# Gate and up projections of a gated MLP as Strassen's seven block products over pairs of batches

**Profile.** One profiled execution on the slowest core, in us unless ns is written; L12 is line 12 of the kernel. 1 busy time (PEld: TensorE's weight loads), 2 busy tenths in 40 slices (PEclk: granted clock), 3 DMA queues, 4 the chain that ended last, 5 costly groups with the idle time before them and its releaser, 6 DMA issues.

```text
span 844.6 us, 10684 instructions
## 1 busy us (share of the span) xinstructions
PE 805.6 (95%) x3609; PEld 641.3 (76%) x3609; DVE 421.4 (50%) x652; ACT 282.4 (33%) x453; POOL 372.2 (44%) x288
## 2 busy tenths in 40 slices
PE   6898999999998889899999999999999999999997
PEld 3674786786786668688888888888888888888885
DVE  5767573774676655444424434434334334433333
ACT  3646655654655334422112212212212112212111
POOL 4437427627628636733433344325423522542232
PEclk9998999999999999999999999999999999999999
DMA  8764313412726274102001101101101200000112
GB/s 239 164 158 142 109 51 110 153 50 73 196 48 191 80 184 115 26 26 37 13 26 27 24 25 25 25 25 25 25 25 16 34 9 16 0 0 1 50 62 88
DMA packets 134458, 56.85 MB, mean 67 GB/s; under 512 B 113036, under 2 KB 115088, under 8 KB 134424
## 3 DMA queue, kind: packets, MB, share of 16 engines
q1 hardware_dynamic: 117912, 52.22, 23.5%
q10 hardware_dynamic: 16512, 4.19, 2.2%
HBM read 43.79 MB, written 12.60 MB: 67 GB/s over the span
## 4 chain that ended last, share of the span: by engine, by line
PE 80%; DVE 5%; POOL 4%; ACT 4%; issue 3%; DMA 2%; SPq 0%; ACTq 0%; POOLq 0%; DVEq 0%
PE bank L540 25%; PE bank L542 25%; PE bank L541 25%; POOL h_lo L1502 2%; PE bank L648 1%; ACT val L862 1%; POOL xt L1519 1%; DMA gb_bc<-g_scratch 1%; PE bank L676 1%; DVE val L1166 1%; DVE inv L1180 1%; DMA wm<-in_L_wmod_dram 1%; POOL f_lo L1486 1%; POOL xt L374 1%; ACT lin L878 0%
## 5 line engine op out<-in xcount | busy, mean ns | idle before, releaser
L381 POOL TENSOR_TENSOR x1res<-x1res,ot 128x512 f32<-128x512 f32 x126 | 163.2, 1295 | 204.4 <-DVE ot L1413 193.8
L540 PE MATMUL bank<-h_hi,f_hi 128*128 128x512 f32 x512 | 201.6, 394 | 2.7 <-POOL h_lo L1502 1.4
L542 PE MATMUL bank<-h_hi,f_lo 128*128 128x512 f32 x512 | 200.9, 392 | 0.0
L541 PE MATMUL bank<-h_lo,f_hi 128*128 128x512 f32 x512 | 200.7, 392 | 0.0
L1413 DVE TENSOR_TENSOR ot<-bank,gb_bc 128x512 f32<-128x512 f32 x128 | 87.9, 691 | 97.2 <-POOL x1res L381 59.8
L1427 DVE TENSOR_TENSOR hid<-bank,gate 128x512 f32<-128x512 f32 x64 | 44.2, 691 | 169.0 <-PE bank L542 162.7
L1052 ACT ACTIVATE gate<-bank 128x512 f32<-128x512 f32 x64 | 38.3, 598 | 235.4 <-PE bank L542 235.4
L540 PEld LDWEIGHTS bank<-h_hi,f_hi 128*128 128x128 f32 x512 | 96.1, 188 | 25.9 <-POOL h_lo L1502 2.6
L542 PEld LDWEIGHTS bank<-h_hi,f_lo 128*128 128x128 f32 x512 | 96.1, 188 | 21.7
L541 PEld LDWEIGHTS bank<-h_lo,f_hi 128*128 128x128 f32 x512 | 96.2, 188 | 21.4
L1057 ACT ACTIVATE hd_hi<-hid 128x512 fp32r<-128x512 f32 x64 | 40.5, 632 | 188.2 <-DVE hid L1427 188.2
(11 more groups left out here) (175 smaller groups left out, 1164.6 us busy)
## 6 DMA issues: line engine op xcount, KB each, us to landing
fraw<-in_L_ffn_W_dram SPq DMA_DIRECT2D x256, 32.0 KB, 1.8
wmx<-in_L_wmod_dram SPq DMA_DIRECT2D x4, 1024.0 KB, 5.6
c_raw<-in_L_ffn_W_dram SPq DMA_DIRECT2D x16, 256.0 KB
xt<-_attn_hidden_states_dram SPq DMA_DIRECT2D x16, 256.0 KB, 2.9
w_hadamard_scratch<-c_out ACTq DMA_DIRECT2D x8, 512.0 KB, 4.4
x_scratch<-xt SPq DMA_DIRECT2D x16, 256.0 KB, 3.0
f2raw<-w_hadamard_scratch SPq DMA_DIRECT2D x8, 512.0 KB, 3.7
x1res<-x_scratch SPq DMA_DIRECT2D x4, 1024.0 KB, 7.6
```

What stands on the lines that cost most here:

```text
L381: eng.tensor_tensor(xr, xr, ot[:, t % 2, :], ALU.add).then_inc(added, 1)
L540: nc.tensor.matmul(o, l_hi, r_hi, start=first, stop=False)
L541: nc.tensor.matmul(o, l_hi, r_lo, start=False, stop=False)
L542: return nc.tensor.matmul(o, l_lo, r_hi, start=False, stop=last)
```

**Starting point.**

| | before |
|---|---|
| median of 3 runs | 845.27 us (844.02 to 846.23) |
| the profiled execution: its time, its span | 846.28 us, 844.6 us |
| TensorE matmuls | 805.6 us busy (95%), 3,609 |
| VectorE | 421.4 us busy (50%), 652 |
| ScalarE | 282.4 us busy (33%), 453 |
| GpSimd | 372.2 us busy (44%), 288 |
| chain that ended last | PE 80%, DVE 5%, POOL 4%, ACT 4% |

**Task.**

```python
B, S, D, H = (4, 512, 512, 2048)
x = x + ga * _L0_attn_ref(h, ...)
h = _layernorm(x, axis=-1) * (1 + cb) + sb
up_gate = jnp.einsum('bsd,hd->bsh', h, W1)
up_lin = jnp.einsum('bsd,hd->bsh', h, W3)
hidden = jax.nn.silu(up_gate) * up_lin
hidden = fwht(hidden)                      # along the 2048 hidden channels
x = x + gb * jnp.einsum('bsh,dh->bsd', hidden, W2)
```

**Change tried.** The weights W1 and W3 of a group of 256 hidden channels, each cut into two halves of the depth, form a matrix of 2 by 2 blocks; the modulated inputs of two batches, cut in the same halves, form another. The 2 by 2 by 2 block products are done in Strassen's (Winograd's) way: seven products of sums of blocks, in place of eight. The sums of the input blocks and their splits (seven high and seven low operands) are made once for each pair of batches. The sums of the weight blocks and their splits are made once for each unit of one group and one pair, in 15 preparations (the group at the change of pair is kept); each preparation also makes the group's part of W2 again. ScalarE copies the first product out of PSUM and VectorE forms the four results with seven additions (each for two blocks of 128 hidden channels). The output tiles are added up in SBUF over the eight groups of a pair, by VectorE, and gb and x1 are applied once, in the last unit of a pair. The second layer norm is done for batches 0 and 1 in the last attention stage, and for batches 2 and 3 tile by tile in units 1 to 4.

```diff
--- before.py
+++ after.py
...
+        HT = KT // 2
...
+        aw_hi = [[put(f"aw_hi{i}_{n}", [P, HT, GH], F32R, r_aw[i][n]) for n in range(NP)] for i in range(2)]
+        aw_lo = [[put(f"aw_lo{i}_{n}", [P, HT, GH], F32R, r_aw[i][n] + AW) for n in range(NP)] for i in range(2)]
+        bx_hi = [put(f"bx_hi{n}", [P, HT, S], F32R, r_bx[n]) for n in range(NP)]
+        bx_lo = [put(f"bx_lo{n}", [P, HT, S], F32R, r_bx[n] + XW) for n in range(NP)]
+        stage = put("stage", [P, 2, KT, S], F32, r_kv)
...
+        UNITS = 2 * NG
+        B_ORDER = (0, 1, 3, 2, 4, 5, 6)
+        PRODUCTS = ((0, 0), (0, 1), (1, 0), (1, 1), (2, 0), (2, 1), (3, 0), (3, 1), (5, 0), (5, 1), (4, 0), (4, 1), (6, 0), (6, 1))
+        COMBINED = (("c11", 0), ("c11", 1), ("u2", 0), ("u2", 1), ("u4", 0), ("u4", 1), ("c12", 0), ("c12", 1),
+                    ("c22", 0), ("u3", 0), ("c22", 1), ("u3", 1), ("c21", 0), ("c21", 1))
+        GATED = (("g0", 0), ("g0", 1), ("g1", 0), ("g1", 1))
+        HIDDEN = ((1, 0), (1, 1), (0, 0), (0, 1))
+        def after(order, u, key):
+            return len(order) * u + (order.index(key) + 1)
+        def product_bank(n, i):
+            return bank[PRODUCTS.index((n, i)) % 4]
...
+        def prep_of(u):
+            return u if u < NG else u - 1
+        def group_of(q):
+            return q if q < NG else UNITS - 2 - q
+        def prep_in(u):
+            if u in (NG - 1, UNITS - 1):
+                return None
+            return u + 1 if u < NG else u
+        def pair_batch(u, j):
+            return 2 * (u // NG) + j
...
+        def a_source(q, n):
+            sa, sb = a_sums(q)
+            return (ftr[0][:, 0:HT, :], ftr[0][:, HT:KT, :], ftr[1][:, 0:HT, :], sa[:, :, :], sb[:, :, :],
+                    ftr[0][:, 0:HT, :], ftr[1][:, HT:KT, :])[n]
...
+        def b_source(p, n):
+            return (quarter(0, 0), quarter(0, 1), t2_tile(p), quarter(0, 0), quarter(1, 0), quarter(1, 1), quarter(0, 1))[n]
...
+            def product(slot, n, i):
+                o = product_bank(n, i)[:, :]
+                hs = slice(i * P, (i + 1) * P)
+                for kt in range(HT):
+                    mm = three(o, aw_hi[slot][n][:, kt, hs], aw_lo[slot][n][:, kt, hs], bx_hi[n][:, kt, :], bx_lo[n][:, kt, :], kt == 0, kt == HT - 1)
+                mm.then_inc(product_done, 1)
+            def unit(u, q, slot, pair_start=None, tiles=None):
+                free_after = {(2, 0): ("s1", 0), (2, 1): ("s1", 1), (3, 0): ("c11", 0), (3, 1): ("c11", 1), (5, 0): ("u2", 0), (5, 1): ("u2", 1),
+                              (4, 0): ("u4", 0), (4, 1): ("u4", 1), (6, 0): ("c12", 0), (6, 1): ("c12", 1)}
+                for n, i in PRODUCTS:
+                    if i == 0:
+                        pe.wait_ge(a_lo, NP * q + n + 1)
...
+                    if n == 0:
+                        if isinstance(u, int) and u == 0:
+                            pe.wait_ge(ot_ready, NB * TT - 1 + i)
...
+                            pe.wait_ge(combined, len(COMBINED) * u - 1 + i)
...
+                    elif n == 1:
+                        pe.wait_ge(f2_lo_done, 2 * q + i + 1)
+                    elif n == 2:
+                        pe.wait_ge(copied, 2 * u + i + 1)
+                    else:
+                        pe.wait_ge(combined, after(COMBINED, u, free_after[(n, i)]))
+                    product(slot, n, i)
+            def outputs(u, j, last=False):
+                order = [(i, t) for i in range(GB) for t in range(TT)]
+                if last:
+                    order = [(i, t) for t in range(TT) for i in range(GB)]
+                seen = set()
+                for i, t in order:
+                    if i not in seen:
+                        seen.add(i)
+                        pe.wait_ge(hid_lo, 4 * u + (2 - 2 * j) + i + 1)
+                    if i == 0:
+                        if not (isinstance(u, int) and u == 0 and j == 1):
+                            pe.wait_ge(out_evac, 8 * u - 4 * j + t + 1)
+                    ts = slice(t * P, (t + 1) * P)
+                    mm = three(out_ps[t][:, :], hd_hi[j][:, i, ts], hd_lo[j][:, i, ts], f2_hi[:, i, :], f2_lo[:, i, :], i == 0, i == GB - 1)
+                    if i == GB - 1:
+                        mm.then_inc(out_full, 1)
...
+            def ffn(u, q, slot, pair_start=None, after_tiles=False, transposed=False, more=True, last=False):
+                unit(u, q, slot, pair_start, 2 * u - 2 if after_tiles else None)
+                outputs(u, 1)
+                if transposed:
+                    tile_transposes(u)
+                outputs(u, 0, last)
+                if more:
+                    hadamard2(q + 1)
+            ffn(0, 0, 0, pair_start=0)
+            ffn(1, 1, 1, transposed=True)
+            for u in range(2, TT + 1):
+                ffn(u, u, u % 2, after_tiles=True, transposed=True)
...
-            def ffn(g, par, b, more):
-                n = (g * NB + b) * GB
...
-                for i in range(GB):
-                    hs = slice(i * P, (i + 1) * P)
-                    for o, f_h, f_l, used, full in ((gate_ps, f1_hi, f1_lo, gate_used, gate_full), (up_ps, f3_hi, f3_lo, up_used, up_full)):
-                        pe.wait_ge(used, n + i + 1)
...
-                        for kt in range(KT):
-                            mm = three(o[:, :], f_h[par][:, kt, hs], f_l[par][:, kt, hs], h2_hi[b][:, kt, :], h2_lo[b][:, kt, :], kt == 0, kt == KT - 1)
-                        mm.then_inc(full, 1)
...
-                for i in range(GB):
-                    pe.wait_ge(hid_lo, n + i + 2)
-                    for t in range(TT):
-                        if i == 0:
-                            pe.wait_ge(contrib, (g * NB + b) * TT + t + 1)
-                        ts = slice(t * P, (t + 1) * P)
-                        mm = three(out_ps[t][:, :], hd_hi[:, i, ts], hd_lo[:, i, ts], f2_hi[:, i, :], f2_lo[:, i, :], i == 0, i == GB - 1)
-                        if i == GB - 1:
-                            mm.then_inc(out_full, 1)
...
+                def copy(i):
+                    act.wait_ge(product_done, after(PRODUCTS, u, (0, i)))
+                    nc.scalar.activation(s1[i][:, :], product_bank(0, i)[:, :], ACT.Copy).then_inc(copied, 1)
...
+                if u and prep_of(u) != prep_of(u - 1):
+                    weight2_to_hi(prep_of(u))
                 for i in range(GB):
+                    if u >= 1:
+                        act.wait_ge(multiplied, after(HIDDEN, u - 1, (0, i)))
+                    copy(i)
+                prepare(0, 1)
+                operands(0, 1)
+                silu_0(0)
+                silu_0(1)
+                if q is not None:
+                    weight2_raw_hi(q)
+                prepare(2)
+                operands(3)
+                silu_1(0)
+                prepare(3)
+                silu_1(1)
+                prepare(4)
+                operands(2)
+                hidden_hi(u, 1, 0)
+                hidden_hi(u, 1, 1)
+                hidden_hi(u, 0, 0)
+                hidden_hi(u, 0, 1)
+                prepare(5, 6)
+                operands(4, 5, 6)
+                if 1 <= u <= TT:
+                    for n in range(2 * u - 2, 2 * u):
+                        tile_modulate(n)
...
+            def weight_tr(q, which):
+                dve.wait_ge(ld_f[which], 16 * KT * NQ * (q + 1))
+                if q >= 1:
+                    dve.wait_ge(a_lo, NP * q)
...
+                nc.vector.transpose(ftr[which][:, :, :], (fraw if q else fraw_first)[which][:, :, :]).then_inc(f_tr, 1)
...
+                def combine(name, n, i, dst, src):
+                    dve.wait_ge(product_done, after(PRODUCTS, u, (n, i)))
+                    nc.vector.tensor_tensor(dst[i][:, :], product_bank(n, i)[:, :], src[i][:, :], ALU.add).then_inc(combined, 1)
...
+                def u4_sum(i):
+                    if u == 0 and i == 1:
+                        dve.wait_ge(xob_ready, NB * TT)
+                    dve.wait_ge(combined, after(COMBINED, u, ("u2", i)))
+                    combine("u4", 3, i, u4, u2)
+                def c12(i):
+                    dve.wait_ge(gated, after(GATED, u, ("g0", i)))
+                    dve.wait_ge(combined, after(COMBINED, u, ("u4", i)))
+                    combine("c12", 5, i, g1, u4)
+                def c22(i):
+                    combine("c22", 4, i, u4, u4)
+                def u3_sum(i):
+                    combine("u3", 4, i, u2, u2)
...
+                def hidden(j, i):
+                    dve.wait_ge(gated, after(GATED, u, ("g1" if j else "g0", i)))
+                    dve.wait_ge(combined, after(COMBINED, u, ("c22" if j else "c21", i)))
+                    tile, gate = (u4[i], g1[i]) if j else (u2[i], s1[i])
+                    nc.vector.tensor_tensor(tile[:, :], tile[:, :], gate[:, :], ALU.mult).then_inc(multiplied, 1)
+                def hidden_lo(j, i):
+                    dve.wait_ge(hid_hi, after(HIDDEN, u, (j, i)))
```

(176 more changed lines are left out.)

647 lines of the change are left out of this document (380 added, 267 removed).

**Outcome.** New time over old: 1.047, so slower.

The changed kernel takes 885.08 us (median of 4 runs, 884.37 to 886.28) against 844.72 us of the kernel before in the same comparison: 1.047 times as long, with a 95% interval of 1.046 to 1.048. The forecast was 838 us, faster.

What follows compares the result with a forecast made beforehand. The prediction took TensorE as the limit, with some stalls from DVE's order: 845.3 - 37.5 (matmuls) + 16 (plain stalls) + 4 (layer norm) + 5 (change of pair) + 5 (start and end) = 837.8; predicted 838 us, 822 to 857.

Steps and rivals of the forecast that it cites:

- isn't last: POOL (GpSimd) in a unit: about 17 us of work, at 1.3 us for 512 columns, so not the last to finish.
- the prediction had 30: Added losses: plain-unit stalls 16 us, layer norm 4, change of pair 5, start and end together 5.
- Fewer matmuls: Gate and up projections on TensorE: 192 matmuls go (44 us), 28 Hadamard matmuls return (6.4 us), net 37.5 us off.
- The stall in a plain unit: TensorE waits about 1.1 us a unit for DVE to empty the first output bank; 16 us over the plain units.
- The rival in the prediction: POOL's denser work slows DVE's SBUF operations: stall 3 us or more in 16 units, attention loss, 858 us; slower overall 0.26.
- The layer norm in units 1 to 4: Layer norm work in units 1 to 4 adds perhaps 4 us to the kernel.
- The change of pair: Moving to the second pair of batches, with its operand sums, adds 5 us.
- The start: More preparation in the last attention stage, where TensorE already rests 3.1 of 20 us; with the end, 5 us.
- the 837.8 of the sum: Whole kernel: 845.3 - 37.5 + 16 + 4 + 5 + 5 = 837.8 us.

**Why the prediction was wrong.**

**The main cause, and the step that failed.** The kernel took 885.1 us and not 838. The prediction charged nothing for GpSimd: it found that GpSimd has 17 us of work in a unit (one group of 256 hidden channels for one pair of batches, some 31 us of matmuls) and "isn't last", and it priced VectorE's operations as they are when undisturbed. That step failed. GpSimd's work in a unit is 17.2 us, and TensorE waits for none of it in the MLP; but VectorE's operations with two inputs in SBUF, and its normalisation of tiles, stood still while GpSimd worked, and they now lie in the chain that feeds TensorE. Holding GpSimd's last four operations of each unit back until VectorE had made the hidden blocks, which adds a wait and takes nothing away, brought 885.1 down to 850.0 us. That is 35.1 of the 47 us by which the forecast was missed. In units 1 to 6 the products with two inputs in SBUF fell from 1,428 to 732 ns on average and the normalisation from 1,495 to 542, while the sums that read PSUM stayed at 681 and 682; where the stages got 35.8 us shorter, VectorE was busy 34.8 us less. With the stores of x1 issued ahead of the weight loads as well, the kernel took 837.65 us.

Where the time lies, as what each stage takes beyond its matmuls at 0.229 us each, in us of the profiled executions:

| stage | changed kernel | GpSimd held back |
|---|---|---|
| later start of the MLP than before | 6.5 | 7.4 |
| unit 0 | 24.2 | 24.1 |
| units 1 to 4 (with layer norm) | 24.8 | 4.9 |
| eight plain units (without layer norm or change of pair) | 17.1 | 1.2 |
| units 7 and 8 (change to the second pair of batches) | 16.0 | 15.8 |
| last unit | 6.5 | 8.1 |
| sum | 95.1 | 61.5 |

The kernel before lost 19.7 us in its own MLP (553.7 us, 2,332 matmuls), so 75.4 us are new where the prediction had 30.

**Fewer matmuls.** The prediction took 192 matmuls off and put 28 back, 37.5 us at 0.229 us each. That was right: the three groups of gate and up matmuls have 448 each in place of 512, and once GpSimd is held back a plain unit of 136 matmuls takes 31.3 us, against 31.1 forecast for the matmuls alone.

**The stall in a plain unit.** The prediction gave VectorE's own order a stall of 1.1 us in each unit, at the first output bank, 16 us in all. Measured were 2.2 us (33.3 - 31.1), and none of it is the order's own: with GpSimd held back and the same order, TensorE does not rest in six such units. Nor is it mainly at the output banks: of the 13.4 us that TensorE waited in the eight plain units, 10.0 were for the low parts of the hidden blocks. It came from collisions such as one product of 2.71 us in place of 0.68, behind a GpSimd operation of 2.40 us. What matters is at which moment GpSimd runs beside VectorE, not whether its results come in time. The forecast stall itself came of adding up durations, 0.7 us for each operation in a row. (Its 25.7 us counts 15 operations, the emptying of the bank among them; 14 end at 24.9. And 25.7 less 24.75 is 0.95 and not 1.1.) Two operations of 0.69 us that follow each other take 1.28 together, so they start 0.60 apart, and 15 of them from 15.1 us end at an estimated 24.2, before TensorE needs the bank at 24.75.

The rival in the prediction named the right mechanism: GpSimd slows VectorE's SBUF operations, 3 us or more in each of 16 units, 858 us. A plain unit lost less than it said, 2.2 us beyond its matmuls; units 1 to 4 lost 6.2 each, and unit 0 and the change of pair much more, so its total was too small.

**The layer norm in units 1 to 4.** Forecast 4 us beyond the plain stall. Measured 37.3 us for a unit against 33.3 for a plain one, 16 us for the four. With GpSimd held back it is 32.4 against 31.3, that is 4.4 us, and there TensorE hardly rests, so these are the 32 transposes that it makes of the tiles. With GpSimd free to run, the lower parts of the weights ran just when VectorE normalised the tiles: that operation took 1,495 ns in place of 542, and TensorE waited 9.4 us for it in the four units.

**The change of pair.** Forecast 5 us. Units 7 and 8, where the operands of the second pair are made, took 77.4 us, 10.8 more than two plain units and 16.0 more than their matmuls; of the 16.0, 9.7 are TensorE's rest, and the others for the most part matmuls at a lower clock (granted 0.93). On top of GpSimd held back and the stores first (837.65 us), cutting GpSimd's operations on the output sums to 32 of 512 columns brought 7.1 us back, and cutting the operand work instead 11.8. With the first cut VectorE's operations on the operands fell from a median of 2.0 and 2.1 us to 1.2: GpSimd was in the way there too. Both cuts also gave clock back: the granted clock of the two units was 0.91 before them, 0.98 and 1.00 after.

**The start.** Forecast, together with the end, 5 us. The term leans on the stretch from 340 to 360 us of the kernel before, read as its last attention stage; but its MLP starts at 290.9 us, and TensorE's rests in that stretch lie in the MLP. In the changed kernel the MLP's first product starts 6.5 us later (297.4 us), with TensorE waiting 5.6 us (0.9 before) for the low part of W2, which sits behind VectorE's other new work. Unit 0 takes 54.5 us where its matmuls are 30.2. 14.5 us of this is one wait that the prediction did not see. The four stores of x1 were put behind 32 weight loads in the SP queue, whose issue takes 15.9 us. ScalarE waits for these stores before it overwrites the tile, with the hidden block behind that in its order. Putting the stores first gave 6.4 us alone and 12.4 us with GpSimd held back. The 5.0 us wait in unit 0 for the sum g, which no edit moved, was not taken apart by a run: the trace shows VectorE adding residuals and transposing weights from 310 to 317 us ahead of it, and ScalarE's SiLU behind its weight work. Its cause stays open.

**That both edits give 837.65 us, close to the 837.8 of the sum, is chance.** The sum had 16 us of stalls in plain units that are not there, and too little for the start and the change of pair.

The rule in the Trainium skill that bears on this is in its page "SBUF — State Buffer", section "Who interferes with whom": VectorE and GpSimd share one pair of SBUF ports as an exclusive lock, and a VectorE instruction with two SBUF inputs contends with a GpSimd instruction that reads SBUF, while one with at most one SBUF input, outside the 2-port modes, does not. By that rule, the trace agrees: 681 and 682 ns for the sums with one input in PSUM whether GpSimd was free to run or held back, 1,428 against 732 ns for the products with two inputs in SBUF. The same page of the Trainium skill, in its section "Summary: rules for kernel authors", says that of two such instructions the second one to issue fully blocks until the first finishes. The product of 2.71 us agrees: it ends 0.55 us after the GpSimd operation of 2.40 us. GpSimd's following 1.73 us in place of 1.30 is the other direction. The normalisation has one input tile and was held up all the same; whether it ran in a 2-port mode no trace here shows.

**What to carry to other kernels.**

Before an engine is called free because its busy time fits, look which of the others shares its way to memory. For every VectorE operation on the chain that feeds TensorE, note whether all its inputs are in SBUF, and what GpSimd does at that moment; GpSimd's work can then be put, with one wait, beside the VectorE operations that read PSUM. And when a unit of work gets new loads or stores, read the issue time of the queue in front of them: a store of 256 KB that frees a buffer should not stand behind 32 small loads.

**What the runs showed of the hardware that was not expected.**

- The price of one collision can be nearly a whole GpSimd operation: a VectorE product of 0.68 us became 2.71 us behind a GpSimd operation on 1,024 columns (2.40 us).
- A layer norm operation with one input tile, xb<-xb,mv,rstd, was also held up: all eight took 1,483 to 1,509 ns with GpSimd free to run and 540 to 545 with it held back; the eight of the kernel before took 542 on average. The statistics of the same tiles were not held up: 676 to 685 ns, though in units 1 and 2 GpSimd worked beside them.
- VectorE operations on 128x512 that follow each other directly start 0.60 us apart, though each is shown with 0.69.
- The granted clock fell with the long rests of TensorE: 0.59 of full speed from 320 to 340 us, around the 14.5 us wait, and 0.92 in the 20 us after it, in which 82 matmuls ran where an undisturbed stretch has 87 (437 in 100 us). These are means over the two levels, 1.2 and 2.4 GHz: in unit 4, after 3.8 us with nothing but eight small transposes, the matmuls came 0.43 us apart for 2 us, and then 0.23 again. Units 1 to 3 have the same rests, ran at 1.00 and took 37.1 us or less, where unit 4, at 0.96, took 38.2. So short rests like these may or may not cost clock, and an edit that moves them can win or lose some 1.1 to 1.5 us a unit by that alone.
